# A new queue order on four engines in an attention kernel, with GpSimd's normalisation behind both sums and the rank

## The chip, the cores and the metric

The kernel runs on one core of one Trainium2 chip. The metric is device time in microseconds (us) for one execution, lower is better. PE is TensorE, DVE is VectorE, ACT is ScalarE, POOL is GpSimd and SP is SyncE.

## The reference

Input x is 32 batches of 256 tokens of 128 channels. Four residual blocks follow one another, each closed by a layer norm over the channels (in short):

```python
# block 1: 16 heads over 64 memory keys + the tokens
dots = einsum('bhid,bhjd->bhij', q, k) * SCALE
dots = einsum('bhij,hk->bkij', dots, pre_proj)     # heads mixed
dots = where(causal, -max, dots)
kth  = top_k(dots, 64)[0][..., -1:]                # 64th largest of a row
attn = softmax(where(dots < kth, -max, dots))
attn = einsum('bhij,hk->bkij', attn, post_proj)
x = layernorm(x + (attn @ v).reshape(...) @ Wout.T + bout)
# block 2: channel mix: sigmoid gate times square(relu(.)) @ W_v
# block 3: 16-head attention of head size 8 with rotary q and k
# block 4: top-1 routing over 8 experts, FF 512
```

## The kernel before

Everything is float32. A batch has 16 heads of block 1, handled in pairs, so a batch is eight *steps* n = 0 to 7 of two heads each, and a row of a pair's scores is two tiles of 128 tokens with 192 and 320 columns. The 32 batches are iterations of a software pipeline: in one iteration, block 1 of batch `it` ("A"), block 2 of `it-1` ("F"), block 3 of `it-2` ("B"), the router of `it-3` ("C") and later stages ("M", "D") run beside one another, each cut into pieces that hang on a step number. There are 256 steps with "A", the first 16 of them without "B", and behind them 16 more steps for block 3 alone and ten rounds of expert tiles.

There is no scheduler. Each engine has its own function `step(it, n, on)` which lists its work in the order in which it is issued, and every hand-over is a semaphore (`wait_ge`, then `sem_inc` by -1 to take it). What an engine issues later can't pass what it waits for. Pieces that this text names:

- **PE**: `scores(m, h)` makes the raw scores of pair m, three steps ahead; `scores1(n)` the scores of block 3; `turn_probs1` transposes block 3's exponentials (it waits `E1_ready`); the 1x4 matmul at L1572 adds up over the rows how many fell out of the window (waits `missed_ready`); `turn_probs` transposes the finished probabilities of the pair before, `attend` and `attend1` multiply by the values, `project` makes keys and values, `batch_work` holds the pieces of the other blocks.
- **ACT**: `scores_out` copies scores to `S`; `count` runs Sign over a pair twice to count entries above a guess, each count giving `signs_ready`; `exp_scores(n)` (L804) makes `E` and waits `E_free`; `exp1` (L746) makes block 3's exponentials and gives `E1_ready`; `keys_out`, `values_out`, `probs_out` and `probs1_out` copy PE's results out.
- **DVE**: `count_above(n, h)` masks by the threshold and counts; `upper_eight` and `lower_eight` take the 16 largest under it; `count_missed` reads PE's 1x4 sum; `choose_kth` picks the 64th value; `repair` loads the number of misses into a register and branches to a slow exact search if it is above zero; `keep(n)` builds unnormalised probabilities `Pr` and the row sums (gives `kept_ready`); `maxima`, `sum_sizes` and `max1_of` are reductions over scores.
- **POOL**: `below(n, h)` turns DVE's mask into candidates; `first_correction` and `second_correction` update the guess of the pair ahead (both wait `signs_ready`); `rank_rows` gives `rank_ready` and `missed_ready`; `normalise(n-1)` waits `kept_ready`, gives `S_free` and `E_free` before its first multiplication, and `probs_ready` at its end; `mask` writes the causal mask, which `maxima` waits for; `spread_keys` (steps 7 and 0 only) spreads block 3's keys.

`E` is one buffer, so `E_free` is given once per step by POOL:

```python
                pool.wait_ge(kept_ready, 1)
                pool.sem_inc(kept_ready, -1)
                pool.sem_inc(S_free, 1)
                pool.sem_inc(E_free, 1)
```

PSUM banks are shared by hand: bank 0 and 1 by `scores1` and `turn_probs1`, bank 2 and 3 by `project` and `scores`, bank 4 and 5 by `turn_probs`, the miss count and the other blocks.

## Time and profile before

| | |
|---|---|
| median of 3 runs (range) | 5055.74 us (5046.05 to 5058.56) |
| the profiled execution's own time | 5039.99 us |
| its span | 5037.6 us |
| PE busy, share of the span | 4019.1 us, 80% |
| DVE | 3556.8 us, 71% |
| ACT | 3054.4 us, 61% |
| POOL | 2401.5 us, 48% |
| mean granted TensorE clock | 0.828 of full |

The span is the time from the first to the last instruction of the profiled execution. Busy shares are averages over the whole kernel; a busy PE is not PE at its peak. "DVEq", "ACTq", "POOLq" and "PEq" in the rows are the engine's own sequencer, which processed a semaphore there: the row then says at which line the engine waited, and the code says for what. Starts of neighbouring instructions overlap by up to 0.2 us, since an engine begins the next while the last drains.

### The profile page before, as it was taken

How to read it: one execution, taken by the hardware profiler on the slowest of the kernel's cores; microseconds unless marked ns; L12 is line 12 of the kernel's file. 1: busy time of each engine (PE TensorE's matmuls, PEld its weight loads, DVE VectorE, ACT ScalarE, POOL GpSimd, SP SyncE). 2: the span in 40 equal slices, each digit the busy share in tenths (PEclk: the TensorE clock that was granted, in tenths of full speed). 3: DMA queues.
4: the chain of work that ended last, by engine and by line, in shares of the span. 5: the costliest groups of instructions: out<-in, count | busy, mean ns of one | idle time of the engine just before them, and what ended most of it. 6: DMA issues, size and time to landing. Idle time of an engine off the chain costs nothing. (4 is left out here: it accounts for less than half of the span.)

```text
span 5037.6 us, 100455 instructions
## 1 busy us (share of the span) xinstructions
PE 4019.1 (80%) x23118; PEld 3346.2 (66%) x23118; DVE 3556.8 (71%) x13315; ACT 3054.4 (61%) x8940; POOL 2401.5 (48%) x5854
## 2 busy tenths in 40 slices
PE   8667878888888888878768788888888888887866
PEld 4456767666666776767656666666667667666755
DVE  2577777777777777777777777777777777777322
ACT  0566666666666666666656666666666676665321
POOL 0355455555555455555545555555545555555212
PEclk9878888888888888888878888888888888987555
DMA  1000000000000000000000000000000000000003
GB/s 32 4 3 4 4 15 5 15 16 14 16 14 16 15 16 5 15 16 15 16 14 15 6 15 16 14 16 15 16 15 16 6 15 16 15 15 13 15 30 100
DMA packets 53720, 80.19 MB, mean 16 GB/s; under 512 B 9308, under 2 KB 40418, under 8 KB 52996
## 3 DMA queue, kind: packets, MB, share of 16 engines
q1 hardware_dynamic: 48132, 64.79, 4.4%
q0 software_dynamic: 4864, 9.00, 0.5%
q14 instruction: 668, 5.47, 0.4%
q8 instruction: 56, 0.92, 0.1%
HBM read 64.78 MB, written 10.10 MB: 15 GB/s over the span
## 5 line engine op out<-in xcount | busy, mean ns | idle before, releaser
L480 POOL TENSOR_TENSOR work<-work,S 128x512 f32<-128x512 f32 x512 | 650.4, 1270 | 1643.2 <-POOLq L519 1274.9
L749 ACT ACTIVATE E<-bank,negmax 128x256 f32<-128x256 f32 x1024 | 401.8, 475 | 1315.3 <-ACTq L746 1315.3
L1370 PE MATMUL bank<-keys,xT 128*128 128x192 f32 (+1 forms) x2048 | 713.2, 509 | 2.7 <-PEq L1343 1.2
L1037 DVE TENSOR_REDUCE neg_top<-S 128x2 f32<-128x384 f32 (+1 forms) x512 | 327.4, 681 | 474.1 <-DVEq L1035 474.1
L1047 DVE SCALAR_TENSOR_TENSOR Pr<-S,kth,E 128x192 f32<-128x192 f32 (+1 forms) x1024 | 436.5, 482 | 225.2 <-DVEq L1045 225.1
L1431 PE MATMUL bank<-ident,E 128*128 128x128 f32 x2048 | 329.0, 313 | 318.2 <-PEq L1343 317.6
L1441 PEld LDWEIGHTS pv_bank<-vals,E1T 128*128 128x128 f32 x4096 | 549.7, 216 | 12.1 <-issue 11.7
L1441 PE MATMUL pv_bank<-vals,E1T 128*128 128x9 f32 x4096 | 543.7, 270 | 5.7 <-PEq L1437 5.3
L547 POOL TENSOR_SCALAR Pr<-Pr,rsumA 128x192 f32<-128x192 f32 (+1 forms) x1024 | 473.7, 481 | 153.2 <-POOLq L540 153.2
L1370 PEld LDWEIGHTS bank<-keys,xT 128*128 128x128 f32 x2048 | 478.8, 257 | 85.9 <-issue 56.0
L822 ACT ACTIVATE signs<-S,fit 128x192 f32<-128x192 f32 (+1 forms) x1024 | 508.8, 517 | 29.0 <-ACTq L818 28.7
L961 DVE SCALAR_TENSOR_TENSOR work<-S,threshold,taken 128x192 f32<-128x192 f32 (+1 forms) x1024 | 464.6, 490 | 85.0 <-DVEq L959 72.2
L822 ACT ACTIVATE signs<-S,neg_t 128x192 f32<-128x192 f32 (+1 forms) x1024 | 515.9, 547 | 10.8 <-ACTq L818 10.6
L1431 PEld LDWEIGHTS bank<-ident,E 128*128 128x128 f32 x2048 | 266.0, 161 | 362.1 <-issue 361.8
L949 DVE TENSOR_REDUCE negmax<-bank 128x2 f32<-128x512 f32 x512 | 330.1, 682 | 249.2 <-DVEq L948 245.0
L1409 PE MATMUL acc_bank<-vals,PT 128*128 (+1 forms) x3072 | 468.5, 313 | 0.0
L812 ACT ACTIVATE E<-S,neg_top 128x192 f32<-128x192 f32 (+1 forms) x1024 | 445.0, 543 | 33.0 <-ACTq L809 33.0
L1409 PEld LDWEIGHTS acc_bank<-vals,PT 128*128 128x128 f32 x3072 | 449.1, 229 | 0.0
L1396 PEld LDWEIGHTS bank<-ident,Pr 128*128 128x128 f32 x2048 | 277.1, 161 | 231.9 <-issue 221.6
L971 DVE MAX8 window<-work 128x8 f32<-128x192 f32 (+1 forms) x1024 | 383.6, 415 | 39.0 <-DVEq L969 28.4
L975 DVE MATCH_REPLACE8 work<-window,work 128x192 f32<-128x192 f32 (+1 forms) x1024 | 410.8, 408 | 0.0
L1396 PE MATMUL bank<-ident,Pr 128*128 128x128 f32 x2048 | 317.2, 305 | 116.9 <-PEq L1343 114.2
(222 smaller groups left out, 8314.9 us busy)
## 6 DMA issues: line engine op xcount, KB each, us to landing
wst<-experts_dram SPq DMA_DIRECT2D x70, 578.0 KB, 4.5
vals<-experts_dram SPq DMA_DIRECT2D x10, 578.0 KB, 4.1
xs<-sorted_dram SPq DMA_DIRECT2D x70, 65.0 KB
xload<-L_attn_x_dram SPq DMA_DIRECT2D x32, 128.0 KB, 2.1
xres<-L_attn_x_dram SPq DMA_DIRECT2D x32, 128.0 KB, 2.1
out_dram<-yout,ids_i POOLq DMA_INDIRECT x80, 2.5
sorted_dram<-xrow,slot_i POOLq DMA_INDIRECT x64, 2.6
keys<-sorted_dram SPq DMA_DIRECT2D x10, 65.0 KB, 2.5
```

The costliest lines, as they stand in the source:

```text
L480: pool.tensor_tensor(work[:, h, :], work[:, h, :], S[n % AHEAD][:, h, :], ALU.add).then_inc(below_ready, 1)
L547: last = pool.tensor_scalar(probs, probs, rsumA[m % 2][:, u:u + 1], 1.0, ALU.mult, ALU.mult)
L812: last = act.activation(E[:, h, c0:c1], S[n % AHEAD][:, h, c0:c1], ACT.Exp, bias=negmax[n % AHEAD][:, h, t:t + 1])
L822: last = act.activation(signs[:, h, c0:c1], S[m % AHEAD][:, h, c0:c1], ACT.Sign, bias=neg_t[:, u:u + 1], accum_out=out[:, u:u + 1])
L961: last = dve.scalar_tensor_tensor(out=work[:, h, c0:c1], in0=S[n % AHEAD][:, h, c0:c1], scalar=threshold[:, u:u + 1], in1=taken[:, 0:1].br ...
L975: dve.match_replace(work[:, h, c0:c1], window[:, u, 0:8], work[:, h, c0:c1], -BIG).then_inc(dve_did, seq.up())
L1047: dve.scalar_tensor_tensor(out=Pr[n % 2][:, PROBS[h][u % T]:PROBS[h][u % T] + c1 - c0], in0=S[n % AHEAD][:, h, c0:c1], scalar=kth[:, u:u + ...
L1370: last = pe.matmul(b[:, c0:c1], xT[:, t * P:(t + 1) * P], keys_flat[:, m, KEYS[h][t][0]:KEYS[h][t][1]], start=True, stop=True)
L1396: last = pe.transpose(b[:, j * P:(j + 1) * P], Pr[prev][:, c0:c0 + P], ident[:, :])
L1409: last = pe.matmul(acc[:, t, :], PT[:, i, :], v, start=False, stop=last_of_batch and i in (5, 7), skip_group_check=True)
L1431: last = pe.transpose(b[:, (2 * jt + t) * P:(2 * jt + t + 1) * P], E1[:, t, h, jt * P:(jt + 1) * P], ident[:, :])
L1441: last = pe.matmul(pv[:, t, h, :], E1T[i][:, jt, t, :], vals1[:, jt, h, :], start=(jt == 0), stop=(jt == T - 1))
```

## The change

What each engine's `step` does in a new order, and how the slow search of `repair` is arranged:

- PE: `scores(n+3)` goes ahead of the miss count. `scores1` runs for pair n+1, behind the miss count, where it stood first in the step for pair n. `restart` goes ahead of `attend1`.
- ACT: `probs_out` moves from the step's end to the next step's start, `exp_scores(n)` from behind the second `count` to ahead of `exp1`, `keys_out` and `values_out` right behind `exp1`, `probs1_out` ahead of the second `count`.
- DVE: `max1_of` comes first, both `count_above` together, then `maxima` (now for pair n+1, so a step after its mask) and `sum_sizes`. `count_missed`, `lower_eight`, `repair` and `choose_kth` go behind all work for other blocks. `repair` comes ahead of `choose_kth`, and the slow search puts its result in the window, which `choose_kth` then reads with rank 0.
- POOL: in both kernels `normalise(n-1)` follows both `below` and `rank_rows`. The change moves it ahead of `spread_keys`, which exists in two steps of eight.

```diff
--- before.py
+++ after.py
@@ -389,9 +390,9 @@
             for it in range(nb - 2, nb + 3):
                 iteration(it, flags(it, nb))
 
-        def live(it, n, d):
-
-            return not isinstance(it, int) or 0 <= it + (n + d) // STEPS < nb
+        def live(it, n, d, lag=0):
+
+            return not isinstance(it, int) or 0 <= it - lag + (n + d) // STEPS < nb
 
         def psum(use):
             return bank[BANK[use]]
@@ -634,12 +635,12 @@
                 if "A" in on:
                     below(n, 1)
                     rank_rows()
+                if live(it, n, -1):
+                    normalise(n - 1)
                 if n == STEPS - 1 and "F" in on:
                     spread_keys(0)
                 if n == 0 and "B" in on:
                     spread_keys(P // 2)
-                if live(it, n, -1):
-                    normalise(n - 1)
...
@@ -834,10 +835,17 @@
             def step(it, n, on):
                 if live(it, n, 2):
                     scores_out(n + 2)
+                if live(it, n, -2):
+                    probs_out()
                 if live(it, n, 1):
                     count(n + 1, guessed, fit[(n + 1) % 2][:, 0, :], signsum[0])
+                if "A" in on:
+                    exp_scores(n)
                 if "B" in on:
                     exp1()
+                if ("A" if n == 0 else "P") in on:
+                    keys_out((n - 1) % STEPS)
+                    values_out(STEPS * (it + (n > 0)) + (n - 1) % STEPS)
                 outs = []
                 if n == 0 and "P" in on:
                     bank_out("xt", TOK, xT_next[:, :], xt_full)
@@ -882,18 +890,11 @@
                     outs += [x2T_ready, bank_free[BANK["x2t"]]]
                 if n == STEPS - 1 and "M" in on:
                     outs += hidden_out(0)
-                if ("A" if n == 0 else "P") in on:
-                    keys_out((n - 1) % STEPS)
-                    values_out(STEPS * (it + (n > 0)) + (n - 1) % STEPS)
+                if "B" in on:
+                    probs1_out()
                 announce(outs)
                 if live(it, n, 1):
                     count(n + 1, neg_t_ready, neg_t, signsum[1])
-                if "B" in on:
-                    probs1_out()
-                if "A" in on:
-                    exp_scores(n)
-                if live(it, n, -1):
-                    probs_out()
 
             def iteration(it, on):
                 for n in range(STEPS):
@@ -983,8 +984,6 @@
 
             def choose_kth():
 
-                dve.wait_ge(rank_ready, 1)
-                dve.sem_inc(rank_ready, -1)
                 dve.tensor_tensor(chosen[:, :, :], place[:, :].unsqueeze(1).broadcast_to([P, 4, WINDOW]),
                                   rank[:, :].unsqueeze(2).broadcast_to([P, 4, WINDOW]), ALU.is_equal).then_inc(dve_did, seq.up())
                 dve.wait_ge(dve_did, seq.n)
@@ -994,38 +993,44 @@
...
-                dve.tensor_copy(kth[:, :], top[:, :, 7]).then_inc(dve_did, seq.up())
...
+                dve.tensor_copy(window[:, :, 0], top[:, :, 7]).then_inc(repair_did, did.up())
+                dve.memset(rank[:, :], 0.0).then_inc(repair_did, did.up())
+                dve.wait_ge(repair_did, did.n)
+                dve.sem_inc(repair_did, -did.reset())
...
-            def repair(n):
-
-                if seq.n:
-                    dve.wait_ge(dve_did, seq.n)
-                    dve.sem_inc(dve_did, -seq.reset())
+            def repair(n, counted):
+
+                dve.wait_ge(dve_did, counted)
+                dve.sem_inc(bank_free[BANK["miss"]], 1)
+                dve.wait_ge(rank_ready, 1)
+                dve.sem_inc(rank_ready, -1)
                 n_missed = dve.value_load(missed_n[0:1, 0:1])
                 with dve.If(n_missed > 0):
                     all_eights(n)
 
-            def sum_sizes(m):
+            def scores_copied():
                 dve.wait_ge(s_copied, 1)
                 dve.sem_inc(s_copied, -1)
                 dve.sem_inc(bank_free[BANK["s_1"]], 1)
+
+            def sum_sizes(m):
...
@@ -1037,12 +1042,15 @@
-            def keep(n):
+            def probs_wanted():
 
                 dve.wait_ge(E_ready, 1)
                 dve.sem_inc(E_ready, -1)
                 dve.wait_ge(P_free, 1)
                 dve.sem_inc(P_free, -1)
+
+            def keep(n):
+
...
@@ -1207,14 +1215,18 @@
             def step(it, n, on):
                 last_batch = isinstance(it, int) and it == nb + 2
                 got = {}
-                if "A" in on:
-                    count_above(n, 0)
                 if live(it, n, 2):
-                    sum_sizes(n + 2)
+                    scores_copied()
                 if "B" in on:
                     max1_of()
                 if "A" in on:
+                    count_above(n, 0)
                     count_above(n, 1)
+                if live(it, n, 1):
+                    maxima(n + 1)
+                if live(it, n, 2):
+                    sum_sizes(n + 2)
+                if "A" in on:
                     upper_eight(0, got)
                 given = []
                 if n == 0 and "C" in on:
@@ -1243,17 +1255,6 @@
                     dve.wait_ge(dve_did, read_out)
                     for free in given:
                         dve.sem_inc(free, 1)
-                if "A" in on:
-                    count_missed()
-                    counted = seq.n
-                    lower_eight(got)
-                    dve.wait_ge(dve_did, counted)
-                    dve.sem_inc(bank_free[BANK["miss"]], 1)
-                if live(it, n, 2):
-                    maxima(n + 2)
-                if "A" in on:
-                    dve.wait_ge(dve_did, seq.n)
-                    choose_kth()
                 if n == 0 and "C" in on:
                     add_attention1()
                 if n == 1 and "F" in on:
@@ -1279,7 +1280,14 @@
                 if n == STEPS - 1 and "C" in on and not last_batch:
                     choose_tiles(0)
                 if "A" in on:
-                    repair(n)
+                    count_missed()
+                    counted = seq.n
+                    lower_eight(got)
+                    repair(n, counted)
+                    probs_wanted()
+                    dve.wait_ge(dve_did, seq.n)
+                    choose_kth()
+                    dve.wait_ge(dve_did, seq.n)
                     keep(n)
                 flush()
 
@@ -1431,11 +1439,14 @@
                             last = pe.transpose(b[:, (2 * jt + t) * P:(2 * jt + t + 1) * P], E1[:, t, h, jt * P:(jt + 1) * P], ident[:, :])
                     last.then_inc(p1_full, 1)
 
-            def attend1(n):
-                for i, h in enumerate(heads_of(n)):
+            def probs1_taken():
+                for i in range(2):
                     pe.wait_ge(p1_ready, 1)
                     pe.sem_inc(p1_ready, -1)
                     give_bank(f"p1_{i}")
+
+            def attend1(n):
+                for i, h in enumerate(heads_of(n)):
                     for t in range(T):
                         for jt in range(T):
                             last = pe.matmul(pv[:, t, h, :], E1T[i][:, jt, t, :], vals1[:, jt, h, :],
@@ -1550,11 +1561,6 @@
                     hidden(0)
 
             def step(it, n, on):
-                if "B" in on:
-                    if n in (0, 4):
-                        pe.wait_ge(keys1_ready, 1)
-                        pe.sem_inc(keys1_ready, -1)
-                    scores1(n)
                 if ("A" if n == 0 else "P") in on:
                     if n == 1:
                         pe.wait_ge(xt_ready, 1)
@@ -1566,28 +1572,35 @@
                     pe.sem_inc(E1_ready, -1)
                     give_bank("s1_1")
                     turn_probs1()
-                if "A" in on:
-                    pe.wait_ge(missed_ready, 1)
-                    pe.sem_inc(missed_ready, -1)
-                    pe.matmul(take_bank("miss")[0:1, 0:4], ones[:, 0:1], missed[:, :], start=True, stop=True).then_inc(missed_full, 1)
                 if live(it, n, 3):
                     if n == 5:
                         pe.wait_ge(xT_ready, 1)
                         pe.sem_inc(xT_ready, -1)
                     for h in range(2):
                         scores((n + 3) % STEPS, h)
+                if "A" in on:
+                    pe.wait_ge(missed_ready, 1)
+                    pe.sem_inc(missed_ready, -1)
+                    pe.matmul(take_bank("miss")[0:1, 0:4], ones[:, 0:1], missed[:, :], start=True, stop=True).then_inc(missed_full, 1)
+                if "B" in on:
+                    probs1_taken()
+                if live(it, n, 1, 2):
+                    if n in (STEPS - 1, 3):
+                        pe.wait_ge(keys1_ready, 1)
+                        pe.sem_inc(keys1_ready, -1)
+                    scores1((n + 1) % STEPS)
                 if live(it, n, -1):
                     turn_probs((n - 1) % 2)
+                if n == 1 and "F" in on:
+                    pe.wait_ge(x1_ready, 1)
+                    pe.sem_inc(x1_ready, -1)
+                if n == 1 and "A" in on:
+                    restart()
                 if n == 0 and "C" in on:
                     pe.wait_ge(pv_free, 1)
                     pe.sem_inc(pv_free, -1)
                 if "B" in on:
                     attend1(n)
-                if n == 1 and "F" in on:
-                    pe.wait_ge(x1_ready, 1)
-                    pe.sem_inc(x1_ready, -1)
-                if n == 1 and "A" in on:
-                    restart()
                 if live(it, n, -1):
                     attend((n - 1) % STEPS, (STEPS * it + n - 1) % RING, last_of_batch=(n == 0))
```

What this does to the queues shows best in the steady loop. **PE, step 2**, from the transposes of block 3's exponentials (E1) on, before:

```order
L1431 MATMUL bank<-ident,E 128x128 [waits E1_ready,bank0_free]
L1431 MATMUL bank<-ident,E 128x128 x3
L1431 MATMUL bank<-ident,E 128x128 [waits bank1_free]
L1431 MATMUL bank<-ident,E 128x128 x3
L1572 MATMUL bank<-missed,ones 1x4 [waits missed_ready,bank5_free]
L1370 MATMUL bank<-keys,xT 128x192 [waits bank2_free]
L1370 MATMUL bank<-keys,xT 128x320
L1370 MATMUL bank<-keys,xT 128x192 [waits bank3_free]
L1370 MATMUL bank<-keys,xT 128x320
L1396 MATMUL bank<-ident,Pr 128x128 [waits probs_ready,bank4_free]
```

and in the changed kernel (its line numbers are up to 12 higher):

```order
L1439 MATMUL bank<-ident,E 128x128 [waits E1_ready,bank0_free]
L1439 MATMUL bank<-ident,E 128x128 x3
L1439 MATMUL bank<-ident,E 128x128 [waits bank1_free]
L1439 MATMUL bank<-ident,E 128x128 x3
L1378 MATMUL bank<-keys,xT 128x192 [waits bank2_free]
L1378 MATMUL bank<-keys,xT 128x320
L1378 MATMUL bank<-keys,xT 128x192 [waits bank3_free]
L1378 MATMUL bank<-keys,xT 128x320
L1584 MATMUL bank<-missed,ones 1x4 [waits missed_ready,bank5_free]
L1369 MATMUL bank<-keys,qT 128x256 [waits p1_ready,bank0_free,bank1_free]
L1369 MATMUL bank<-keys,qT 128x256 x3
```

The 1x4 matmul of `missed` stood right behind the transposes. Now the four score matmuls are between them, and block 3's score matmuls (`qT`) of the next pair follow it.

**ACT, from the exponentials of the scores** (`E<-S`) to those of block 3 (`E<-bank`), before:

```order
L812 ACTIVATE E<-S,neg_top 128x192 [waits negmax_ready,E_free]
L812 ACTIVATE E<-S,neg_top 128x320
L812 ACTIVATE E<-S,neg_top 128x192
L812 ACTIVATE E<-S,neg_top 128x320
L703 ACTIVATE PT<-bank 128x512 [waits pt_full] x2
L703 ACTIVATE S<-bank 128x512 [waits S_free,s_full]
L703 ACTIVATE S<-bank 128x512 [waits s_full]
L822 ACTIVATE signs,signsum<-S,fit 128x192 [waits guessed]
L822 ACTIVATE signs,signsum<-S,fit 128x320
L822 ACTIVATE signs,signsum<-S,fit 128x192
L822 ACTIVATE signs,signsum<-S,fit 128x320
L749 ACTIVATE E<-bank,negmax 128x256 [waits negmax1_ready]
```

and in the changed kernel:

```order
L704 ACTIVATE S<-bank 128x512 [waits S_free,s_full]
L704 ACTIVATE S<-bank 128x512 [waits s_full]
L704 ACTIVATE PT<-bank 128x512 [waits pt_full] x2
L823 ACTIVATE signs,signsum<-S,fit 128x192 [waits guessed]
L823 ACTIVATE signs,signsum<-S,fit 128x320
L823 ACTIVATE signs,signsum<-S,fit 128x192
L823 ACTIVATE signs,signsum<-S,fit 128x320
L813 ACTIVATE E<-S,neg_top 128x192 [waits negmax_ready,E_free]
L813 ACTIVATE E<-S,neg_top 128x320
L813 ACTIVATE E<-S,neg_top 128x192
L813 ACTIVATE E<-S,neg_top 128x320
L750 ACTIVATE E<-bank,negmax 128x256 [waits negmax1_ready]
```

Before, two copies of probabilities, two of scores and a count stand between `E<-S` and the following `E<-bank`, which belongs to the next step. Now `E<-bank` of the same step stands right behind `E<-S`.

**DVE, the end of step 3**, from the miss count to the register load, before:

```order
L1014 TENSOR_REDUCE missed_n<-bank 1x1 [waits missed_full]
L982 MAX window<-work 128x8 [waits dve_did] x4
L1037 TENSOR_REDUCE neg_top<-S 128x2 [waits dve_did,s_masked]
L1037 TENSOR_REDUCE neg_top<-S 128x2
L988 TENSOR_TENSOR chosen<-place,rank 128x64 [waits dve_did,rank_ready]
L991 TENSOR_TENSOR chosen<-chosen,window 128x64 [waits dve_did]
L993 TENSOR_REDUCE kth<-chosen 128x4 [waits dve_did]
L1093 TENSOR_REDUCE lgs<-lg_raw 128x2 [waits lg_ready]
L1095 TENSOR_TENSOR lg<-lg_raw,lgs 128x16 [waits dve_did]
L1070 TENSOR_SCALAR yout<-yacc,mv,rstd 128x128 [waits y_rstd_ready,yout_free]
L1070 TENSOR_SCALAR yout<-yacc,mv,rstd 128x128
L1021 TENSOR_LOAD missed_n [waits dve_did]
```

and in the changed kernel, from the work for other blocks on:

```order
L1101 TENSOR_REDUCE lgs<-lg_raw 128x2 [waits lg_ready]
L1103 TENSOR_TENSOR lg<-lg_raw,lgs 128x16 [waits dve_did]
L1078 TENSOR_SCALAR yout<-yacc,mv,rstd 128x128 [waits y_rstd_ready,yout_free]
L1078 TENSOR_SCALAR yout<-yacc,mv,rstd 128x128
L1016 TENSOR_REDUCE missed_n<-bank 1x1 [waits dve_did,missed_full]
L983 MAX window<-work 128x8 [waits dve_did] x4
L1024 TENSOR_LOAD missed_n [waits dve_did,rank_ready]
L1025 COMPARE_AND_BRANCH
```

The maxima are gone from here (they run earlier, for the pair ahead), the work on `lgs` and `yout` is in front of the miss count instead of behind it, and the load comes before the kth value is chosen.

## Rows read from the trace of the kernel before

**Rows 1.** The page's busy time of each engine and share of the span.
```profile
PE 4019.1 (80%) x23118; PEld 3346.2 (66%) x23118; DVE 3556.8 (71%) x13315; ACT 3054.4 (61%) x8940; POOL 2401.5 (48%) x5854
```

**Rows 2.** Timeline, start and duration in us: end of `keep` in steps 0, 16, 255.
```profile
192.64 0.18 DVE L1051 RECIPROCAL rsumA<-psumA 128x4 f32<-128x4 f32 x1
...
439.58 0.18 DVE L1051 RECIPROCAL rsumA<-psumA 128x4 f32<-128x4 f32 x1
...
4685.32 0.18 DVE L1051 RECIPROCAL rsumA<-psumA 128x4 f32<-128x4 f32 x1
```

**Rows 3.** Stretches: us, busy of PE, PEld, DVE, ACT, POOL, PEclk, DMA, GB/s.
```profile
439.00:4686.00 4247.00, 3456.52 (x20653) 2911.48 (x20653) 3226.77 (x12196) 2787.12 (x8179) 2190.25 (x5349) 0.85 0.04 13
...
2513.90:2537.60 23.70, 3.81 (x29) 2.90 (x28) 23.16 (x90) 1.81 (x8) 1.77 (x2) 0.64 0.02 6
```

**Rows 4.** Waits, whole kernel: us in total, times, longest.
```profile
DVE neg_top L1037 <- DVEq L1035: 474.1, 255, 3.7
...
DVE Pr L1047 <- DVEq L1045: 225.1, 255, 1.3
```

**Rows 5.** Timeline of DVE in one plain step (step 3 of a batch).
```profile
3043.71 0.42 DVE L961 SCALAR_TENSOR_TENSOR work<-S,threshold,taken 128x192 f32<-128x192 f32 x1
...
3045.18 1.28 DVE L949 TENSOR_REDUCE negmax<-bank 128x2 f32<-128x512 f32 x2
...
3050.72 0.15 DVE L1014 TENSOR_REDUCE missed_n<-bank 1x1 int32<-1x4 f32 x1 [0.33 <-DVEq L1013]
3050.80 1.39 DVE L982 MAX8 window<-work 128x8 f32<-128x192 f32 x4
...
3054.66 0.21 DVE L988 TENSOR_TENSOR chosen<-place,rank 128x64 f32<-128x64 f32 x1
...
3055.17 0.22 DVE L993 TENSOR_REDUCE kth<-chosen 128x4 f32<-128x64 f32 x1
...
3057.38 0.42 DVE L1047 SCALAR_TENSOR_TENSOR Pr<-S,kth,E 128x192 f32<-128x192 f32 x1 [1.04 <-DVEq L1045]
...
3059.13 0.18 DVE L1051 RECIPROCAL rsumA<-psumA 128x4 f32<-128x4 f32 x1
```

**Rows 6.** Timeline of POOL in the same step, and one `normalise` early on.
```profile
3044.79 1.27 POOL L480 TENSOR_TENSOR work<-work,S 128x512 f32<-128x512 f32 x1 [5.34 <-POOLq L519]
...
3047.45 1.27 POOL L480 TENSOR_TENSOR work<-work,S 128x512 f32<-128x512 f32 x1 [0.57 <-POOLq L479]
...
3050.49 1.85 POOL L547 TENSOR_SCALAR Pr<-Pr,rsumA 128x192 f32<-128x192 f32 x4 [0.55 <-POOLq L540]
...
245.06 1.85 POOL L547 TENSOR_SCALAR Pr<-Pr,rsumA 128x192 f32<-128x192 f32 x4 [0.55 <-POOLq L540]
```

**Rows 7.** Timeline of ACT: block 3's exponentials, and an `exp_scores` that waited for `E_free`.
```profile
3046.59 1.57 ACT L749 ACTIVATE E<-bank,negmax 128x256 f32<-128x256 f32 x4 [3.73 <-ACTq L746]
...
245.02 1.71 ACT L812 ACTIVATE E<-S,neg_top 128x192 f32<-128x192 f32 x4 [1.41 <-ACTq L809]
```

**Rows 8.** Timeline of PE: transposes, miss count and scores at full and at half pace.
```profile
3048.60 1.07 PE L1431 MATMUL bank<-ident,E 128*128 128x128 f32 x8 [1.45 <-PEq L1343]
3050.37 0.19 PE L1572 MATMUL bank<-missed,ones 128*1 128x4 f32 x2 [0.70 <-PEq L1343]
3050.52 3.75 PE L1370 MATMUL bank<-keys,xT 128*128 128x192 f32 x8
...
3035.30 1.97 PE L1370 MATMUL bank<-keys,xT 128*128 128x192 f32 x8
...
4692.59 1.94 PE L1431 MATMUL bank<-ident,E 128*128 128x128 f32 x8 [2.94 <-PEq L1343]
...
230.05 0.19 PE L1572 MATMUL bank<-missed,ones 128*1 128x4 f32 x2 [5.48 <-PEq L1343]
230.20 3.61 PE L1370 MATMUL bank<-keys,xT 128*128 128x192 f32 x8
233.64 1.04 PE L1396 MATMUL bank<-ident,Pr 128*128 128x128 f32 x8
```

13 lines of the change are left out of this document (7 added, 6 removed).

## The prediction

> **What bounds the kernel now.** I read the page's busy shares first [rows 1]: PE at 80% is the fullest engine and DVE stands at 71%, so none is saturated and the order of the queues decides. The ends of `keep` [rows 2] give the pace: 246.9 us for the 16 steps up to the first with block 3 beside it, 15.4 each, then 4245.7 us for 239 steps, 17.76 each. In that stretch DVE is busy for 3226.8 us of 4247 [rows 3]. Of its waits the largest is `maxima` for POOL's mask, 474 us over 255 steps, and then the gap ahead of `keep`, 225 us [rows 4]. In the plain step one sees both: `keep` starts 1.04 after the work before it [rows 5], which is the register load, the branch and the two waits behind them, one after the other. So today's round is one of DVE and POOL: counts, `below`, rank, `normalise`, mask, `maxima`, `choose_kth`, `keep`. PE and ACT hang beside it.
>
> **What the change takes away.** `maxima` works on a mask of the step before, so the 474 us of waiting go. The load stands behind `lower_eight` (1.39 [rows 5]), whose run covers most of the 1.04; its 0.88 per step go too. Together that is up to 700 us if nothing takes their place. The moved `normalise` matters in steps 7 and 0 only. In the other six POOL's order is the old one, so the heading's words about the sums and the rank describe a place that it had already.
>
> **What takes their place: a ring through all engines.** I follow the new queues from the moment at which ACT may start `exp_scores(n)`. That moment is `E_free`, which POOL gives when it reaches `normalise(n-1)`, behind both `below(n)` and the rank. Before, `exp_scores` stood late in ACT's step, and PE's miss count hung on neither it nor block 3's scores of that step. Now:
>
> 1. `exp_scores(n)`: 1.71 by [rows 7], 1.60 where ACT's groups overlap.
> 2. `exp1(n)` stands behind it on ACT: 1.57, and PE's transposes start 2.01 after its start [rows 7, 8]. PE waits `E1_ready` there, and everything below is queued behind that wait.
> 3. Eight transposes, then eight score matmuls. At full pace 1.07 and 1.97 [rows 8], less some 0.3 of overlap: 2.7. At half pace 1.94 and 3.75, less 0.4: 5.3.
> 4. Miss count on PE to `count_missed` on DVE: 0.35 (3050.37 to 3050.72 [rows 5, 8]).
> 5. `count_missed` and `lower_eight`: 1.47, and 0.04 to the next.
> 6. `choose_kth`: 0.73 (3054.66 to the end at 3055.39), and 0.04.
> 7. `keep(n)`: 1.93 (3057.38 to 3059.31).
> 8. Four semaphore instructions (`flush`, two for the copied scores, one for block 3's). No row has just these; it is between nothing and the 1.04 seen for a load and more. I take 0.2, close to nothing, since `keep`'s end covers the first ones.
> 9. `max1_of(n+1)`, now first: 1.28.
> 10. First `count_above(n+1)` to `below`'s start on POOL: 1.08 (3043.71 to 3044.79 [rows 5, 6]).
> 11. First `below` to second, with `first_correction` between: 2.66 (3044.79 to 3047.45).
> 12. Second `below`, rank, to `normalise`: 3.04 (3047.45 to 3050.49). `exp_scores` starts 0.04 ahead of that (245.02 against 245.06 [rows 6, 7]): 3.0. Here the ring closes.
>
> The parts without PE's item 3 add up to 1.60 + 2.01 + 0.35 + 1.51 + 0.77 + 1.93 + 0.2 + 1.28 + 1.08 + 2.66 + 3.0 = 16.4 us. Each hangs on the one before, in the same pair or the next, so the sum is the length of a step, not a latency that other pairs fill.
>
> **PE's pace in the ring.** PE has about 14.5 us of work per step (3456.5 over 239 [rows 3]), so after it finishes `attend`, `project` and the other blocks' pieces it idles for some 5 to 7 us (21 less 14.5) until `E1_ready`. In the early stretch of the kernel before, a gap of 5.48 us is followed by scores that take 3.61, not 1.97, and only then by transposes at 1.04 [rows 8]: after such a gap the first four to six us of work run at the half pace, like the lower of TensorE's two levels. That is exactly the ring's piece. All of it at half pace is 5.3, all at full 2.7. The early rows are the nearest, so I take 4.9, a little under the half-pace end. The step is then 16.4 + 4.9 = 21.3 us.
>
> **What lies beside it.** The other blocks' work on DVE now sits ahead of `count_missed`, where DVE waits for PE anyway: `upper_eight` is done about when `exp_scores` starts, and the miss count comes nearly 9 us later (items 1 to 4). So the pieces that made the mean step of 17.76 longer than the plain one of [rows 5] (15.6) should vanish in that wait, and I cost them at nothing. If that cover were gone, each would cost its own duration in its step, 2.1 us in the mean (17.76 less 15.65). ACT's whole step is about 12 us (3054.4 over 256 [rows 1]), under the 21.3. All of it lies between one `exp_scores` and the next, so the first count for the next pair ends some 13 us after the ring's start with a us of waiting for PE in it, and POOL asks for it only when the first `below` ends, at 16.9 (items 1 to 10 and 1.27). The copies of the scores are some 3 us before that, at 10, and DVE asks for them at 13.1 (items 1 to 7). The DMA share is 0.04 [rows 3] and stays. The slow search, taken once, costs its 23.7 us [rows 3] in both.
>
> **The sum.** 239 steps at 21.3 are 5091, with the search 5114, against 4245.7: +869. The 16 early steps have no `exp1`, no block 3 transposes and no `max1_of`; there the ring goes from `exp_scores` over `keys_out` (with the hop about 0.9, an estimate from the 0.6 that ACT's copies take) to the scores at half pace, 3.55, and on: 17.6 against 15.4, +35. The 352 us behind step 255 hold block 3 alone and the expert tiles; I take no change there, between -40 and +15, as `attend1` leaves block 3's round but the copy out of `probs1_out` enters it. The profiled execution took 5040.0, so 5040 + 869 + 35 = 5944. The median of the runs stands 16 us above that execution, so the forecast for the median is 5960.
>
> **Rivals.**
>
> *The clock stays up.* If PE's work spreads so that the ring's piece runs at the full pace, item 3 is 2.7, a step 19.1, and the whole 5960 - 2.2 x 239 = 5434. For it: the stretch's granted clock is 0.85 now [rows 3]. Against it: every gap of about 5 us in the early steps is followed by slow scores. 8%. Something between the two, with a time of 5500 to 5800, gets another 7%.
>
> *Transposes don't bring the clock back.* In the ring PE resumes with eight transposes, in the early rows it resumed with real matmuls. If transposes alone leave it at the lower level, all of item 3 takes 5.3, a step 21.7, and the whole 6055. By the Trainium skill (TensorE: Matmul & The Clock Gate, Part 4: PE-mode transpose) the full level doesn't engage for transpose-mode work, as that doesn't count as busy in the same way; by that rule this rival is the case. The last line of [rows 8] shows transposes at full pace behind slow matmuls, which doesn't test it. 20%.
>
> *Faster: the ring doesn't close.* If `E1_ready` of the pair is up when PE reaches it, because ACT gets through both exponentials early, the miss count is not held back. The bound is then ACT's own round: its 12 us per step, plus the piece in which it waits for POOL between its first count and `E_free` (`first_correction`, `below`, rank: 1.4 + 3.0). That is 16.3 against 17.76, so 239 x 1.4 less, and with the search about 4740. It decides where POOL gives `E_free` before DVE's counts of the step. The queue shows it behind them, so I see no way there. 3%.
>
> *The change doesn't do what it says.* If the ring's items overlapped across pairs and the removed waits came back as others of the same size, it would be 5056. 2%.
>
> **How the numbers follow.** The main case (with item 3 between 4.5 and 5.2) has 60% and spans 5840 to 6050, as item 8, the 0.3 of overlaps and the early steps are each good for some tens of us. With the transposes' rival the range goes to 6090. At the low end I go to 5700, part of the way to the full-clock case. About 15 us, 0.3%, is what a measurement can tell from none. Slower has 0.95, faster 0.04, the same 0.01.
>
> **What the changed profile would show.** Ends of `keep` 21 us apart, nearly alike for all eight steps. DVE's largest wait at `count_missed`, 5 us or more per step, and nearly none at `maxima`. PE's largest gap ahead of block 3's transposes, 5 to 7 us, and these at 1.9 and the scores behind them near 3.5. ACT's largest wait at `E_free`, starting together with POOL's `normalise`. The mean granted clock under 0.8. If `keep` ends come 19 apart with scores at 2.0, the clock was wrong; if DVE's wait at `count_missed` is under 1 us, the ring was.

## The result, and the profile after

The changed kernel takes 5822.63 us (median of 4 runs, 5819.26 to 5828.64), the kernel before 5050.9 us in the same comparison. The ratio is 1.1529, with a 95% interval of 1.1506 to 1.1553. The profiled execution took 5819.88 us, with a span of 5818.1 us.

The page's busy times of the changed kernel:

```profile
PE 3818.2 (66%) x23118; PEld 3294.4 (57%) x23118; DVE 3868.8 (66%) x13316; ACT 3093.4 (53%) x8940; POOL 2480.5 (43%) x5854
```

No engine is fuller than 66%; before, PE was at 80% [rows 1]. DVE is busier than before by 312 us, of which the last section tells, ACT and POOL by 39 and 79. The ends of `keep` in steps 0, 16 and 255, from the timeline of DVE:

```profile
191.41 0.18 DVE L1059 RECIPROCAL rsumA<-psumA 128x4 f32<-128x4 f32 x1
...
476.05 0.18 DVE L1059 RECIPROCAL rsumA<-psumA 128x4 f32<-128x4 f32 x1
...
5475.03 0.18 DVE L1059 RECIPROCAL rsumA<-psumA 128x4 f32<-128x4 f32 x1
```

Beside [rows 2] the early 16 steps take 284.6 us, 37.7 more than before; the 239 steps behind them 4999.0 us, 753.2 more; and what follows 343.1 us, 9 less. So all of the loss lies in the steps. The largest waits of ACT, PE, POOL and DVE:

```profile
ACT E L813 <- ACTq L810: 1972.8, 255, 31.4
...
PE bank L1439 <- PEq L1351: 1678.9, 240, 10.3
POOL work L481 <- POOLq L520: 1198.0, 253, 26.0
POOL moved L533 <- POOLq L532: 1080.1, 254, 5.9
DVE missed_n L1016 <- DVEq L1015: 931.9, 256, 7.7
```

Each is taken in about every step, and each is of several us: ACT at `E_free` ahead of `exp_scores`, PE at `E1_ready` ahead of block 3's transposes, DVE at the miss count. The 474 us at `maxima` [rows 4] are gone from the list. One round of the changed kernel, in the timeline:

```profile
3658.71 1.70 ACT L813 ACTIVATE E<-S,neg_top 128x192 f32<-128x192 f32 x4 [7.74 <-ACTq L810]
3658.74 2.15 POOL L548 TENSOR_SCALAR Pr<-Pr,rsumA 128x192 f32<-128x192 f32 x4 [0.55 <-POOLq L541]
...
3660.32 1.54 ACT L750 ACTIVATE E<-bank,negmax 128x256 f32<-128x256 f32 x4
...
3662.30 1.94 PE L1439 MATMUL bank<-ident,E 128*128 128x128 f32 x8 [7.49 <-PEq L1351]
3664.04 2.73 PE L1378 MATMUL bank<-keys,xT 128*128 128x192 f32 x8
...
3666.70 0.19 PE L1584 MATMUL bank<-missed,ones 128*1 128x4 f32 x2
...
3667.05 0.15 DVE L1016 TENSOR_REDUCE missed_n<-bank 1x1 int32<-1x4 f32 x1 [5.75 <-DVEq L1015]
...
3669.33 0.42 DVE L1055 SCALAR_TENSOR_TENSOR Pr<-S,kth,E 128x192 f32<-128x192 f32 x1
...
3673.79 1.27 POOL L481 TENSOR_TENSOR work<-work,S 128x512 f32<-128x512 f32 x1 [6.04 <-POOLq L520]
...
3676.41 1.27 POOL L481 TENSOR_TENSOR work<-work,S 128x512 f32<-128x512 f32 x1 [0.27 <-POOLq L480]
...
3679.42 0.91 ACT L813 ACTIVATE E<-S,neg_top 128x192 f32<-128x192 f32 x2 [7.68 <-ACTq L810]
3679.45 0.94 POOL L548 TENSOR_SCALAR Pr<-Pr,rsumA 128x192 f32<-128x192 f32 x2 [0.55 <-POOLq L541]
```

Read it as a relay with one runner at a time. ACT and POOL start together at 3658.7, then PE, then DVE, then POOL, and 20.7 us later ACT and POOL start together again. Against the twelve items of the prediction, with medians over the steps that have block 3:

| items | what | predicted | measured |
|---|---|---|---|
| 1, 2 | `exp_scores`, then to PE's transposes | 1.60 + 2.01 | 1.61 + 1.99 |
| 3 | transposes and scores on PE | 4.9 | 1.73 + 2.40 |
| 4 to 7 | miss count to the end of `keep` | 0.35 + 1.51 + 0.77 + 1.93 | 0.35 + 1.50 + 0.78 + 1.93 |
| 8 to 10 | end of `keep` to the first `below` | 2.56 | 2.54 |
| 11, 12 | `below` to `below`, to `exp_scores` | 2.66 + 3.0 | 2.62 + 3.0 |
| | a step | 21.3 | 20.5 |

Steps n = 1 to 7 take 20.4 to 20.6 us in the median. Step 0 takes 23.6 in the 24 batches that a return of the hardware loop precedes, and 20.4 to 20.8 in the six others: five that are written out, and the first of the loop. The pace of PE within the ring, in stretches of the trace (us, then busy of PE, PEld, DVE, ACT, POOL, then PEclk, DMA share, GB/s):

```profile
3654.80:3662.30 7.50, 0.01 (x1) 0.03 (x1) 6.39 (x23) 3.59 (x10) 5.93 (x13) 0.77 0.00 0
3662.30:3664.20 1.90, 1.90 (x9) 1.90 (x10) 0.00 (x0) 1.68 (x5) 1.47 (x5) 0.50 0.00 0
3664.20:3666.80 2.60, 2.60 (x11) 1.75 (x9) 0.00 (x0) 2.43 (x9) 0.17 (x1) 0.71 0.17 50
3666.80:3675.00 8.20, 8.20 (x65) 7.24 (x64) 7.51 (x26) 4.16 (x14) 1.78 (x4) 1.00 0.00 1
```

In the gap PE does nothing. Its transposes then run at a granted clock of 0.50, the scores at 0.71 in the mean, and all that follows at 1.00.

### The profile page after: what moved, and what is told of

The parts are those of the page before. It is cut to its first block and busy times, and to the rows that moved or that the text cites. A ratio compares the mean times of both kernels' runs of the same rounds, so it can differ in the third digit from the quotient of the medians.

```text
span 5818.1 us, 100200 instructions
## 1 busy us (share of the span) xinstructions
PE 3818.2 (66%) x23118; PEld 3294.4 (57%) x23118; DVE 3868.8 (66%) x13316; ACT 3093.4 (53%) x8940; POOL 2480.5 (43%) x5854
## 5 line engine op out<-in xcount | busy, mean ns | idle before, releaser
L1439 PE MATMUL bank<-ident,E 128*128 128x128 f32 x2048 | 492.2, 421 | 1678.9 <-PEq L1351 1678.9
L813 ACT ACTIVATE E<-S,neg_top 128x192 f32<-128x192 f32 (+1 forms) x1024 | 436.4, 496 | 1972.8 <-ACTq L810 1972.8
L1439 PEld LDWEIGHTS bank<-ident,E 128*128 128x128 f32 x2048 | 400.1, 222 | 1722.5 <-issue 1722.3
L1378 PE MATMUL bank<-keys,xT 128*128 128x192 f32 (+1 forms) x2048 | 665.8, 483 | 121.0 <-PEq L1351 121.0
L962 DVE SCALAR_TENSOR_TENSOR work<-S,threshold,taken 128x192 f32<-128x192 f32 (+1 forms) x1024 | 690.5, 729 | 7.8 <-DVEq L960 7.8
L1016 DVE TENSOR_REDUCE missed_n<-bank 1x1 int32<-1x4 f32 x256 | 38.3, 150 | 931.9 <-DVEq L1015 931.9
L1378 PEld LDWEIGHTS bank<-keys,xT 128*128 128x128 f32 x2048 | 505.3, 272 | 201.4 <-issue 183.5
L1452 PEld LDWEIGHTS pv_bank<-vals,E1T 128*128 128x128 f32 x4096 | 504.7, 201 | 14.9 <-issue 11.3
L533 POOL TENSOR_TENSOR moved<-fit,signsum 128x4 f32<-128x4 f32 x256 | 51.3, 200 | 1080.1 <-POOLq L532 1080.1
L1452 PE MATMUL pv_bank<-vals,E1T 128*128 128x9 f32 x4096 | 505.4, 260 | 2.9 <-PEq L1445 1.5
L704 ACT ACTIVATE E1T<-bank 128x512 f32<-128x512 f32 x512 | 306.5, 611 | 154.9 <-ACTq L803 142.2
```

What stands on the lines that cost most here:

```text
L813: last = act.activation(E[:, h, c0:c1], S[n % AHEAD][:, h, c0:c1], ACT.Exp, bias=negmax[n % AHEAD][:, h, t:t + 1])
L962: last = dve.scalar_tensor_tensor(out=work[:, h, c0:c1], in0=S[n % AHEAD][:, h, c0:c1], scalar=threshold[:, u:u + 1], in1=taken[:, 0:1].br ...
L1378: last = pe.matmul(b[:, c0:c1], xT[:, t * P:(t + 1) * P], keys_flat[:, m, KEYS[h][t][0]:KEYS[h][t][1]], start=True, stop=True)
L1439: last = pe.transpose(b[:, (2 * jt + t) * P:(2 * jt + t + 1) * P], E1[:, t, h, jt * P:(jt + 1) * P], ident[:, :])
L1452: last = pe.matmul(pv[:, t, h, :], E1T[i][:, jt, t, :], vals1[:, jt, h, :], start=(jt == 0), stop=(jt == T - 1))
```

## The experiments

Every kernel here is the changed one with the edit shown. Ratios are to the kernel before.

**Does the miss count hang on block 3 and the scores? (e1_miss_before_scores)** On PE the 1x4 matmul goes ahead of the scores of three steps on.

```diff
                     turn_probs1()
+                if "A" in on:
+                    pe.wait_ge(missed_ready, 1)
+                    pe.sem_inc(missed_ready, -1)
+                    pe.matmul(take_bank("miss")[0:1, 0:4], ones[:, 0:1], missed[:, :], start=True, stop=True).then_inc(missed_full, 1)
                 if live(it, n, 3):
...
                         scores((n + 3) % STEPS, h)
-                if "A" in on:
-                    pe.wait_ge(missed_ready, 1)
-                    pe.sem_inc(missed_ready, -1)
-                    pe.matmul(take_bank("miss")[0:1, 0:4], ones[:, 0:1], missed[:, :], start=True, stop=True).then_inc(missed_full, 1)
```

> The changed kernel with one edit: PE's 1x4 miss count stands ahead of the eight score matmuls again, still behind the wait for block 3's exponentials. Ring theory: the scores (2.42 us in the changed kernel's trace) leave the ring, so a step is 20.5 - 2.4 = 18.1 us and the time 5823 - 239 x 2.4 - 16 x 3 = about 5200 (5150 to 5300). Rival (PE's miss count is not on the path, the step is set by ACT's round or PE's own work): under 1% of change, 5770 to 5870.

Measured: 5417.37 us, ratio 1.0737 (1.0716 to 1.0759). Steps 1 and 6 take 18.2 and 18.15 us (20.5 less the 2.4 of the scores), as the ring has it. The others take 18.7 to 20.2 (step 0, with the loop's return, 21.05), since a shorter ring leaves less cover. In steps 2 and 3 DVE comes to the miss count 0.7 and 0.9 us after it could have had it (1.04 and 1.24 us behind PE's matmul in the median, elsewhere 0.35), so its own work sets the pace there. In step 5, POOL's `write_rows` is now in the way of `below`:

```profile
3007.09 1.12 POOL L595 DMA_INDIRECT out_dram<-yout,ids_i  x1 [1.11 <-POOLq L593]
3008.51 0.98 POOL L595 DMA_INDIRECT out_dram<-yout,ids_i  x1 [0.30 <-issue]
3009.49 1.30 POOL L481 TENSOR_TENSOR work<-work,S 128x512 f32<-128x512 f32 x1
```

The direction and two of the steps support the ring. The expected total missed by over 200 us: it took the other blocks' cover for granted.

**Open the ring at E. (e2_two_e, e3_norm_first)** Two `E` buffers in the first, chosen by n % 2, with `E_free` given once more at the start. In the second, `normalise(n - 1)` goes first in POOL's step, so that `E_free` comes ahead of both `below` and the rank.

```diff
-        E = sb("E", P, 2, W0 + W1)
+        E2 = [sb(f"Eh{i}", P, 2, W0 + W1) for i in range(2)]
...
-            act.sem_inc(E_free, 1)
+            act.sem_inc(E_free, 2)
```

```diff
             def step(it, n, on):
+                if live(it, n, -1):
+                    normalise(n - 1)
...
                     rank_rows()
-                if live(it, n, -1):
-                    normalise(n - 1)
```

> The changed kernel with two buffers for the exponentials E instead of one, so that the exponentials of a pair needn't wait until GpSimd reaches the normalisation of the pair before. Nothing moves in any queue. Ring theory: the ring opens at this wait, what is left is DVE's and POOL's path over the miss count (about 13 us) and PE's own 14.5 us of work, so a step is 15 to 16 us and the time 4450 to 4750, under the kernel before. Rival (the place of the normalisation matters because POOL does it late and the probabilities come late to PE): then this does little, 5600 to 5850.

> The changed kernel with GpSimd's normalisation moved to the front of its step, ahead of both sums and the rank; E is one buffer. Ring theory: E is given back right after the probabilities are built, and the ring is keep, exponentials, block 3's exponentials, transposes, scores, miss count, kth value: about 11.5 to 13 us. PE's own work then binds, 15 to 16 us a step, 4450 to 4750, as with two buffers. Rival (a pair's sums on POOL now stand behind 1.9 us of normalising, which delays the thresholds): a step is longer by up to 1.9 us than with two buffers, 4900 to 5150.

Measured: 4616.61 us, ratio 0.9148 (0.9133 to 0.9163), and 4623.7 us, ratio 0.9162 (0.9146 to 0.9177). Either edit alone turns a loss of 15% into a gain of over 8%. The page of the kernel with two buffers:

```profile
PE 3952.7 (86%) x23118; PEld 3437.3 (74%) x23118; DVE 3899.1 (84%) x13316; ACT 3103.1 (67%) x8940; POOL 2534.9 (55%) x5854
```

DVE and PE are now nearly full. Its waits no longer have `exp_scores` among them, and the miss count waits 23.7 us in all. With `normalise` first, ACT waits 107.6 us for `E_free` where the changed kernel waits 1972.8.

**Both at once. (e8_two_e_norm_first)** The two edits together.

> Both cures together: two buffers for E and the normalisation first. Each alone opened the ring (4617 and 4624 us). If the ring is open with either, the other adds nothing and DVE's own 84% busy queue binds: 4560 to 4640. If each left a part of the wait, the time falls below 4500.

Measured: 4629.87 us, ratio 0.9182 (0.9164 to 0.92). The second cure adds nothing to the first; they open the same ring.

**What does `normalise`'s place do in steps 7 and 0? (e7_spread_before_norm)** POOL's part of the change is undone alone: `spread_keys` goes ahead of `normalise` again.

```diff
-                if live(it, n, -1):
-                    normalise(n - 1)
                 if n == STEPS - 1 and "F" in on:
                     spread_keys(0)
                 if n == 0 and "B" in on:
                     spread_keys(P // 2)
+                if live(it, n, -1):
+                    normalise(n - 1)
```

> The changed kernel with its GpSimd edit undone: block 3's keys are spread ahead of the normalisation again in steps 7 and 0. Ring theory: the spreading (2.4 us with its waits) enters the ring in two steps of eight, 64 x 2.4 = +154 us: about 5975 (5940 to 6000). Rival (the place of the normalisation within GpSimd's step isn't on the path): 5823 within 15.

Measured: 6025.33 us, ratio 1.1957 (1.1933 to 1.1981), 203 us above the changed kernel, where some 150 had been expected. POOL's second `below`, the spreading and `normalise` in a step 7:

```profile
3235.26 1.27 POOL L481 TENSOR_TENSOR work<-work,S 128x512 f32<-128x512 f32 x1 [0.27 <-POOLq L480]
...
3238.26 1.89 POOL L577 TENSOR_TENSOR keys<-kT,routing 64x1024 f32<-64x1024 f32 x1
...
3240.70 1.33 POOL L548 TENSOR_SCALAR Pr<-Pr,rsumA 128x192 f32<-128x192 f32 x3 [0.55 <-POOLq L541]
```

From the second `below` to `normalise` it is 5.44 instead of 3.04. Steps 7 and 0 grow by 2.9 and 3.2 us (medians 23.4 and 26.8): the 2.4, and the rest on PE, whose scores took 2.96 to 3.45 us behind the longer gap. So the edit that the title speaks of saves time; the loss is with the other engines' new order.

**Which place in ACT's queue closes the ring? (e6_exp1_first, e10_e_last, e12_exp_back)** `exp_scores(n)` moves step by step towards the end of ACT's step: behind `exp1`; behind `exp1`, `keys_out` and `values_out`; and, as before the change, behind the other blocks' copies and the second count too. The middle one of the edits:

```diff
-                if "A" in on:
-                    exp_scores(n)
                 if "B" in on:
                     exp1()
                 if ("A" if n == 0 else "P") in on:
                     keys_out((n - 1) % STEPS)
                     values_out(STEPS * (it + (n > 0)) + (n - 1) % STEPS)
+                if "A" in on:
+                    exp_scores(n)
```

> The changed kernel with block 3's exponentials ahead of block 1's on ScalarE, so that they no longer stand behind the wait for the buffer E; GpSimd and PE unchanged. Ring theory: PE's transposes, scores and miss count leave the ring. What is left goes from E's return over its exponentials, the kth value, keep and the sums back to it (12.7 us), so DVE's, ACT's and PE's own rounds bind: 15.5 to 17 us a step, 4600 to 4950. Rival (the wait for E itself is the cost, wherever block 3's exponentials stand): 5500 to 5823.

> As the run with block 3's exponentials first, and with the two copies of keys and values (which give PE the banks that the scores need) ahead of block 1's exponentials too. That run took 5305 because, by its trace, the scores still waited for those copies, which stood behind the wait for E. Ring theory: now nothing that PE's miss count waits for stands behind E, so the ring is open and the time is 4550 to 4800. Rival (a part of the ring remains elsewhere on ScalarE): 5000 to 5305.

> The changed kernel with one part of the change undone: exp_scores(n) goes back towards the end of ACT's step, behind the second count; E stays one buffer and the other engines keep the new order. Theory (the ring is closed by exp_scores standing ahead of exp1, of keys_out and values_out and of the other blocks' copies, not by the order of PE, DVE or POOL): nothing that PE waits for stands behind E_free any longer, so the miss count is not held. What is left of the ring is E_free, exp_scores 1.6, keep 1.9, then 2.5, 2.6 and 3.0 to the next E_free, 11.7 us, under DVE's own work of 14 to 15 per step, so the time should be near that of the kernel with two E buffers (4617): 4550 to 4800, and ACT's waits at E_free under 300 us in all. Rival (what is ahead of exp_scores now delays it so far that keep waits for it, which gives the time back as a wait of DVE at keep): 4900 to 5200, with over 400 us of DVE's waits at the row sums' first instruction. Rival (exp_scores' place isn't the cause): 5700 or more, steps 20 apart as in the changed kernel.

Measured: 5304.87 us, ratio 1.0527 (1.0506 to 1.0548); 5022.07 us, ratio 0.9946 (0.9929 to 0.9963); and 4680.03 us, ratio 0.9289 (0.9264 to 0.9314). The first missed what it expected, and the timeline shows why:

```profile
3034.25 1.04 PE L1439 MATMUL bank<-ident,E 128*128 128x128 f32 x8
3037.70 1.70 ACT L813 ACTIVATE E<-S,neg_top 128x192 f32<-128x192 f32 x4 [4.92 <-ACTq L810]
...
3039.31 0.57 ACT L704 ACTIVATE keys<-bank 128x512 f32<-128x512 f32 x1
3039.79 0.57 ACT L704 ACTIVATE vals<-bank 128x512 f32 x1
...
3040.03 3.62 PE L1378 MATMUL bank<-keys,xT 128*128 128x192 f32 x8 [4.74 <-PEq L1351]
```

The transposes are early now, at full pace, but the scores behind them write banks 2 and 3, which ACT empties with `keys_out` and `values_out`, and these still stand behind `exp_scores`. The gap has moved by one piece of PE's queue, in steps 0, 1, 3, 4 and 6; in steps 2, 5 and 7 the scores run at full pace. The second missed too: its time lies in the range of its rival, in which a part of the ring remains elsewhere on ACT. There the next piece does it, the copy of the expert tile's tokens:

```profile
3055.12 1.70 ACT L813 ACTIVATE E<-S,neg_top 128x192 f32<-128x192 f32 x4 [3.95 <-ACTq L810]
3055.45 1.84 POOL L548 TENSOR_SCALAR Pr<-Pr,rsumA 128x192 f32<-128x192 f32 x4 [0.84 <-POOLq L541]
...
3056.84 0.36 ACT L704 ACTIVATE xsT<-bank 128x256 f32<-128x256 f32 x1
...
3057.54 0.19 PE L1584 MATMUL bank<-missed,ones 128*1 128x4 f32 x2 [4.00 <-PEq L1351]
```

The miss count waits 4.00 us and starts 0.34 behind the end of that copy (3057.20), with which it shares bank 5. In step 0 it is the copy of block 3's values and in step 2 that of block 3's result (`x3T`), which empty the same bank; the median steps run from 15.1 to 21.7 us. With all of ACT's copies ahead of `exp_scores` the ring is open: ACT's waits at `E_free` are down to 35 us, as its expectation had it, with every other engine in the new order and `E` still one buffer:

```profile
ACT E L813 <- ACTq L810: 35.4, 61, 1.4
```

**What is the slow pace worth? (e4_fill_gap, e5_fill_more, e9_fill_all)** Extra 128x128 matmuls, whose results nobody reads, fill PE's gap ahead of the transposes: 14 in each step, then 15 to 25 by step, then 22 to 29.

```diff
                 batch_work(n, on)
+                if {"A", "B"} <= on:
+                    for _ in range((22, 23, 22, 24, 29, 27, 24, 24)[n]):
+                        pe.matmul((pv_bank if n == 1 else acc_bank)[:, 3 * P:4 * P], ident[:, :], ident[:, :], start=False, stop=False, skip_group_check=True)
```

> The changed kernel with 14 extra 128x128 matmuls of the identity into unused PSUM columns, in the gap in which PE waits for block 3's exponentials; their results are never read. Clock theory: PE then resumes at the full pace, transposes take 0.9 instead of 1.73 us and scores 1.85 instead of 2.42, a step is 1.4 us shorter and the time 5823 - 335 = about 5490 (5430 to 5600). Rival (the slow transposes and scores after the gap are not of the clock): no gain, 5800 to 5900.

> As the run with 14 extra matmuls, but with 15 to 25 of them by step, enough to leave PE idle for under 1.5 us ahead of block 3's transposes in every step (14 left 2.4 to 5 us, and only the step with the shortest gap, 2.4 us, ran at full pace: 19.1 us instead of 20.5). Clock theory: transposes 0.9 and scores 1.85 in all steps, a step 19.1 us, 5823 - 239 x 1.4 = about 5490 (5450 to 5600). Rival (pace isn't restored by PE being busy): 5800 to 5850, as with 14.

> The changed kernel with 22 to 29 extra matmuls by step, 3 to 8 more in steps 1 to 6 than the run before, which left 2.1 to 2.5 us idle in seven steps and had transposes at 0.9 but scores at 2.7 to 3.3 us there; the one step without a gap had 0.9 and 1.82 and was 19.05 us long. Clock theory: with the gaps near nothing nearly all steps are 19.1 to 19.5 us, about 5500 (5440 to 5620). Rival (full pace in that one step has another reason): stays at 5750 or above.

Measured: 5823.85 us, ratio 1.1543 (1.152 to 1.1566); 5786.89 us, ratio 1.1484 (1.1461 to 1.1507); 5609.14 us, ratio 1.1111 (1.1078 to 1.1144). The first two missed, the first with a time in its rival's range. In most steps they left gaps of some 2 to 5 us, and the pace was still lost there. In the median, all of the piece ran at full pace only in step 2 of the first, and in steps 0 and 1 of the second. Two steps of the first:

```profile
3012.67 1.94 PE L1439 MATMUL bank<-ident,E 128*128 128x128 f32 x8 [2.59 <-PEq L1351]
3014.41 2.60 PE L1378 MATMUL bank<-keys,xT 128*128 128x192 f32 x8
...
3033.44 1.06 PE L1439 MATMUL bank<-ident,E 128*128 128x128 f32 x8 [2.45 <-PEq L1351]
3034.34 1.89 PE L1378 MATMUL bank<-keys,xT 128*128 128x192 f32 x8
```

And one of the second:

```profile
3028.16 1.14 PE L1439 MATMUL bank<-ident,E 128*128 128x128 f32 x8 [2.11 <-PEq L1351]
3029.10 3.54 PE L1378 MATMUL bank<-keys,xT 128*128 128x192 f32 x8
```

In the third only 0 to some 1.6 us stay idle in most steps, and both pieces run at full pace:

```profile
3027.22 1.06 PE L1439 MATMUL bank<-ident,E 128*128 128x128 f32 x8 [1.58 <-PEq L1351]
3028.12 1.89 PE L1378 MATMUL bank<-keys,xT 128*128 128x192 f32 x8
```

Its steps 1, 3, 4 and 6 take 19.05 to 19.2 us, the 19.1 that the prediction gave for a ring at full pace. The others take more: 20.7 in step 2, where the scores still took 3.34, 20.0 in step 5, and 23.6 in step 0, where the ring at full pace and the loop's return would give 22.2. In step 0 PE is no longer idle ahead of the transposes, so there the extra matmuls hold them up. The whole, 5609, is within what had been expected. So at least 213 of the 772 us lost are those of the slow pace. At 1.4 us in each of 239 steps it would be 335, an estimate. Even that leaves over 400 us: a ring at full pace, at 19.1, is still longer than the old step of 17.8.

**A better version. (e11_two_e_count_apart)** Two `E` buffers, and DVE's second `count_above` behind `maxima`, so that it doesn't run beside POOL's first `below`.

```diff
                     count_above(n, 0)
-                    count_above(n, 1)
                 if live(it, n, 1):
                     maxima(n + 1)
+                if "A" in on:
+                    count_above(n, 1)
```

> Two buffers for E, and on VectorE the second count stands behind the maxima instead of right behind the first. In the run with two buffers VectorE is 84% busy, and its second count's 192- and 320-column operations last up to 1.5 us where 0.5 is usual, while GpSimd's sum of the first half runs. If that is the cost, the four operations come back to 0.45 in the mean, DVE's busy time falls by some 200 us or more and the time from 4617 to 4400 to 4550. Rival (PE, 86% busy, or the path over the sums binds, and the sum of the second half now comes later): 4600 to 4700.

Measured: 4599.55 us, ratio 0.911 (0.9094 to 0.9126), the best kernel of this study. The counts with 320 columns on DVE, in the changed kernel and then in this one:

```profile
L962 DVE SCALAR_TENSOR_TENSOR work<-S,threshold,taken 128x320 f32<-128x320 f32 x512 | 536.5, 1048 | 0.0
```

```profile
L963 DVE SCALAR_TENSOR_TENSOR work<-S,threshold,taken 128x320 f32<-128x320 f32 x512 | 279.7, 546 | 0.0
```

They fall to about half, since this one has no count beside `below` with 320 columns. Of the counts with 192 columns one now meets it: they rise from 212.0 us in the kernel with two buffers to 284.5. DVE's busy time falls by 149 us against the kernel with two buffers alone (3899.1 to 3750.5), but the time by only 17, less than had been expected. That DVE was not the only bound any more (PE is busy for 85% of the span) is likely, but no run shows it.

## Why the prediction was right, and where it was off

**The ring.** This is what the prediction rested on, and it holds item by item (the table above), but for the size of item 3. Most of the signs that it named are there: DVE's largest wait at the miss count, next to none at `maxima` (3.5 us in all), PE's gap ahead of the transposes, 5.5 to 8.1 us in the medians of the steps, and ACT's start together with `normalise`. Three are not as named. The wait at the miss count is 3.6 us a step in the mean (931.9 over 256; 5.75 in the step shown) and not 5 or more, step 0 is longer than the others, and the mean granted clock is 0.808 and not under 0.8. Cutting the ring at `E` in two ways, or moving `exp_scores` back, removes all of the loss and more, while e6 and e10 show that a half-way place in ACT's queue only moves the wait to the next bank. The mean wait at the miss count is under 5 us because DVE's other pieces, which vary from step to step, take up part of the room: its median is 0.8 us in step 2 and 6.4 in step 5.

**Item 3, the pace of PE, was mis-sized.** The transposes run at half pace as foreseen (1.94 in the rows). The scores were to be near 3.5, as behind the early kernel's gaps [rows 8], and take 2.4: their first part is at half pace, the rest at full. So the first four to six us of work behind the gap did not all run at half pace, as the prediction had it; transposes and scores together last 4.13, and the end of that is at full. The prediction's estimate of 4.9 became 4.13, so a step is 20.5, not 21.3, and 239 steps are 191 us less. The rows that were the nearest showed scores that came straight behind the gap; here eight transposes are ahead of them, and the clock is back before the scores end. Where e6 has the scores straight behind a gap (of 4.74), they take 3.62 again.

**Transposes did not keep the clock down.** That rival, which was to give 6055 us, did not come. The granted clock is 0.50 in the transposes and 0.71 in the scores, so it rose with only transposes and the first scores behind the gap, and in the filled kernel of e9 the transposes run in 1.06 us. Whether they alone would have brought it back no run separates, since scores always follow. The Trainium skill (TensorE: Matmul & The Clock Gate, Part 4: PE-mode transpose) says that the full level doesn't engage for transpose-mode work. By that rule the step would have been 21.7. The trace speaks against it for this kernel: the median step is 20.5, and the transposes of e9 run at full pace.

**A term that was missing.** The steps' sum had nothing for the return of the hardware loop, since a plain step, from whose rows it was built, has none. It costs 3.1 us in 24 batches, 75 us. Together: 191 less and 75 more is 116 less for the 239 steps (753 against 869). The early steps came out at 37.7 for 35, the tail at 9 less for 0, and the median stood 3 us, not 16, above the profiled execution. That is 135 of the 137 us between 5960 and 5823. The forecast is nearer than its parts: the slow scores that did not come and the returns that were left out partly cancel, which is luck.

**What the removed waits were worth.** The prediction put the waits that go at up to 700 us if nothing took their place. With the ring opened by two buffers the kernel is 429 us faster than the one before (5045.45 less 4616.61, in the same comparison). With one buffer and `exp_scores` back in its late place, the rest of the new order gives 358 (5037.69 less 4680.03). The changed kernel hides this behind a wait of its own making. The kernel before with two buffers was not run, so what a second buffer alone is worth in the old order stays open.

**Cover.** That the other blocks' pieces cost nothing held in the changed kernel, where the medians of steps 1 to 7 differ by 0.2 us. It held for that length of ring only: in e1, where the ring is 18.15 us, pieces of DVE (steps 2 and 3) and POOL (step 5) come out from under it.

## What to carry to other kernels

Moving work forward in an in-order queue is dangerous where the moved instruction waits for a token that comes late: all that is queued behind it, copies that free PSUM banks above all, inherits the wait. So follow each semaphore from its giver round to its giver, one pair or tile later, and add up the hops; if the sum is above the present step, the new order loses whatever it removes. A second buffer at the token (here one more `E`) or giving it earlier removed the whole loss here, as did moving the waiting instruction behind all the copies; places half-way gave only a part of that (5305 and 5022 us, against 4617 to 4680). And extra matmuls to keep a clock up paid little as long as they left part of the gap: 14 to 25 of them brought 0 to 0.6%, 22 to 29 brought 3.7%, and none of these came near to opening the ring.

## What the runs showed of the hardware

**DVE held up by POOL.** The second count of DVE, beside POOL's first `below` in the changed kernel's timeline:

```profile
3629.00 0.55 DVE L962 SCALAR_TENSOR_TENSOR work<-S,threshold,taken 128x320 f32<-128x320 f32 x1
...
3629.81 1.55 DVE L962 SCALAR_TENSOR_TENSOR work<-S,threshold,taken 128x320 f32<-128x320 f32 x1
```

```profile
3629.74 1.27 POOL L481 TENSOR_TENSOR work<-work,S 128x512 f32<-128x512 f32 x1 [1.93 <-POOLq L520]
```

The same instruction takes 0.55 us alone and 1.55 where it starts 0.07 behind `below`, which ends at 3631.01; the count ends 0.35 later. `below` takes its usual 1.27, so the two did not slow each other alike: the count was held up nearly as long as `below` ran. The Trainium skill (SBUF — State Buffer, Who interferes with whom) states that a DVE instruction with two SBUF inputs contends with a GpSimd instruction that reads SBUF, and it calls such contention an exclusive lock. The count reads `S` and `taken`, both in SBUF, and the trace agrees with its 1.55 for 0.55. Over the kernel `count_above` is busy for 690.5 us, against 464.6 before: 226 of DVE's 312 us more. In the ring this costs nothing: the second `below` starts at 3632.35 behind `first_correction`, a us after the count's end.

**The loop's return.** On DVE, between `keep` of a batch's last step and the first reduction of the next batch, in the timeline:

```profile
3647.49 0.18 DVE L1059 RECIPROCAL rsumA<-psumA 128x4 f32<-128x4 f32 x1
3650.81 1.29 DVE L950 TENSOR_REDUCE negmax<-bank 128x2 f32<-128x512 f32 x2 [3.13 <-DVEq L949]
```

The 3.13 us stand where the loop's backward branch is, only in the iterations that loop. The kernel before has nearly the same gap at its returns; there step 0 is 21.5 us behind a return and 18.4 to 18.8 elsewhere. What the time goes into no trace here shows. No run tried a longer loop body to save returns.

**PE's pace behind short gaps.** In the kernels with extra matmuls, gaps of 2.45 and 2.59 us stood ahead of pieces at full and at half pace, and one of 2.11 ahead of transposes at full and scores at half pace (3.54). So the length of a gap alone does not tell the pace behind it. In e9, where most steps have at most 1.6 us, the pace stayed in most.
